# Denominators of a linear attention on 32 rows a block: one reciprocal a tile, spread over the channels by TensorE

### What is the reference?

```python
def attn(x, wqkv, wo):              # x: 32 sequences, 256 tokens, 128 channels; 16 heads of 8 channels
    q, k, v = split(x @ wqkv)       # q and k through relu, then split into heads
    kv = cumsum(k[..., :, None] * v[..., None, :], axis=tokens)
    num = einsum('bhnd,bhnde->bhne', q, kv)
    den = einsum('bhnd,bhnd->bhn', q, cumsum(k, axis=tokens))[..., None] + 1e-5
    return merge_heads(num / den) @ wo

x = x + layernorm(attn(layernorm(x), wqkv, wo))
x = x + layernorm(four_expert_layers(layernorm(x), ...))   # 4 layers, 4 experts, top 2
```

### What does the change do?

`den` becomes 128x128. For each block of 128 tokens, a narrow matrix `head_of` (two columns a head, 32 in all) makes 32 rows of denominators, so the four blocks stand beneath each other on 128 partitions. One reciprocal of 128x128 makes `drec`. Four products with the 0/1 matrix `spread` copy each row to the 8 channels of its head, into `ps_b`, and ScalarE copies that to `rec`. The reciprocal stands ahead of the second mask; the products stand after the routing products of the tile; the next tile's query product, which also writes `ps_b`, waits for ScalarE's copy.

```diff
--- before.py
+++ after.py
@@ -158,6 +158,7 @@
         a_cum, a_qc, a_den_ps, a_den, a_rec = sem("a_cumk"), sem("a_qcumk"), sem("a_den_psum"), sem("a_den"), sem("a_rec")
         a_s_ps, a_s = sem("a_scores_psum"), sem("a_scores")
         a_num = sem("a_num_psum")
+        a_drec, a_rec_ps = sem("a_den_reciprocal"), sem("a_rec_psum")
         a_y = sem("a_y")
         a_o_ps, a_o, a_on = sem("a_o_psum"), sem("a_o"), sem("a_o_normed")
         a_x1 = sem("a_x1")
@@ -339,7 +340,9 @@
             x1 = asb("x1", [P, NT * TILE])
             w1s = asb("w1s", [P, E * F])
             w1all = asb("w1all", [P, (L - 1) * E * F])
-            den, yT = asb("den", [P, TILE]), asb("yT", [P, TILE])
+            den, yT = asb("den", [P, P]), asb("yT", [P, TILE])
+            head_of, spread = asb("head_of", [P, HEADS, 2]), asb("spread", [P, TILE])
+            drec = asb("drec", [P, P])
             rec = asb("rec", [P, TILE])
             zero = asb("zero", [P, ROWS * W // P // ZEROS])
             blank = asb("blank", [P, P])
@@ -434,6 +437,7 @@
                 g = nc.gpsimd
                 g.memset(zero[:], 0.0)
                 g.memset(ident[:], 0.0)
+                g.memset(spread[:], 0.0)
                 g.memset(causal128[:], 1.0)
                 g.memset(headbd[:], 1.0)
                 g.memset(ones[:], 1.0)
@@ -443,6 +447,8 @@
                 pool.wait_ge(s_pool0, 1)
                 g.affine_select(out=ident[:], in_=ident[:], compare_op=ALU.not_equal, fill=1.0, base=0,
                                 pattern=[[-1, P]], channel_multiplier=1)
+                g.affine_select(out=spread[:], in_=spread[:], compare_op=ALU.not_equal, fill=1.0, base=0,
+                                pattern=[[-32, NB], [-2, HEADS], [0, HD]], channel_multiplier=1)
                 g.affine_select(out=causal128[:], in_=causal128[:], compare_op=ALU.is_ge, fill=0.0, base=0,
                                 pattern=[[1, P]], channel_multiplier=-1)
                 g.affine_select(out=headbd[:], in_=headbd[:], compare_op=ALU.is_ge, fill=0.0, base=0,
@@ -582,16 +588,12 @@
                     dve.wait_ge(a_cum, t + 1)
                     v.tensor_tensor(qcumk[:], qT[par][:], cumk[:], ALU.mult).then_inc(a_qc, 1)
 
-                def reciprocal(t, part):
-
-                    if part == 0:
-                        dve.wait_ge(a_den, t + 1)
-                        if not isinstance(t, int) or t > 0:
-                            dve.wait_ge(a_y, t)
-                    c = slice(part * P, (part + 1) * P)
-                    last = v.reciprocal(rec[:, c], den[:, c])
-                    if part == NB - 1:
-                        last.then_inc(a_rec, 1)
+                def reciprocal(t):
+
+                    dve.wait_ge(a_den, t + 1)
+                    if not isinstance(t, int) or t > 0:
+                        dve.wait_ge(a_rec_ps, t)
+                    v.reciprocal(drec[:], den[:]).then_inc(a_drec, 1)
 
                 def mask(t, b, fresh):
                     if not fresh:
@@ -656,25 +658,22 @@
                     mask(t, 0, not prev)
                     if nxt:
                         x_norm(t + 1, n)
+                    reciprocal(t)
                     mask(t, 1, not prev)
-                    reciprocal(t, 0)
                     if prev:
                         o_stats(t - 1, m)
                     mask(t, 2, False)
-                    reciprocal(t, 1)
                     if prev:
                         make_x1(t - 1, m)
                         x1_stats(t - 1, m + 1)
                     mask(t, 3, False)
                     if nxt:
                         q_cumk(t + 1, 1 - par)
-                    reciprocal(t, 2)
                     if nxt:
                         make_state(t + 1, 1 - par, 0)
                         make_state(t + 1, 1 - par, 1)
                     if prev:
                         make_u(t - 1, m + 1)
-                    reciprocal(t, 3)
                     if split_in(t) is not None:
                         split(split_in(t))
 
@@ -685,6 +684,7 @@
                 dve.wait_ge(s_const, 1)
                 for c in range(2):
                     v.tensor_copy(causal[c * C:(c + 1) * C, :], causal128[c * C:(c + 1) * C, c * C:(c + 1) * C])
+                v.tensor_copy(head_of[:], headbd[:].rearrange("p (h e) -> p h e", e=HD)[:, :, 0:2])
                 v.reduce_sum(jmask[:], headbd[:].rearrange("p (r j e) -> p j r e", r=R, j=JR)[:, :, :, 0], axis=AX.X).then_inc(s_pool2, 1)
                 q_cumk(0, 0)
                 make_state(0, 0, 0)
@@ -719,6 +719,11 @@
                         act.wait_ge(a_on, t)
                     a.activation(o_sb[:], ps_b[:], ACT.Identity).then_inc(a_o, 1)
 
+                def spread_rec(t):
+                    act.wait_ge(a_rec_ps, t + 1)
+                    wait(act, a_y, t)
+                    a.activation(rec[:], ps_b[:], ACT.Identity).then_inc(a_rec, 1)
+
                 def rows_T(t):
 
                     act.wait_ge(z_uT_ps, t - 1)
@@ -767,6 +772,8 @@
                     if 0 <= t - 1 < NT:
                         copy_o(t - 1)
                     logits_and_counts(t)
+                    if t < NT:
+                        spread_rec(t)
                     if t + 1 < NT:
                         evacuate(t + 1, (t + 1) % 2)
                     if split_in(t) is not None:
@@ -799,8 +806,8 @@
                     spread_q(par, range(3, JR)).then_inc(a_qx, 1)
                     act.wait_ge(a_den_ps, t + 1)
                     if not isinstance(t, int) or t > 0:
-                        act.wait_ge(a_rec, t)
-                    a.activation(den[:], ps_a[:], ACT.Identity, bias=epsc[:, 0:1]).then_inc(a_den, 1)
+                        act.wait_ge(a_drec, t)
+                    a.activation(den[:], ps_a[:, 0:P], ACT.Identity, bias=epsc[:, 0:1]).then_inc(a_den, 1)
 
                 act.wait_ge(s_pool0, 1)
                 evacuate(0, 0)
@@ -886,8 +893,7 @@
                         last.then_inc(s_b1late_ps, 1)
 
                 def qk(t):
-                    if not isinstance(t, int) or t > 1:
-                        pe.wait_ge(a_o, t - 1)
+                    wait(pe, a_rec, t)
                     pe.wait_ge(a_xT, t + 1)
                     mm(ps_b[:], wqkv_sb[:, 0:D], xnT[:], start=True, stop=True).then_inc(a_q_ps, 1)
                     mm(ps_a[:], wqkv_sb[:, D:2 * D], xnT[:], start=True, stop=True).then_inc(a_k_ps, 1)
@@ -919,7 +925,18 @@
                 def denominator(t):
                     pe.wait_ge(a_qc, t + 1)
                     pe.wait_ge(a_state, t * 2 + 2)
-                    mm(ps_a[:], headbd[:], qcumk[:], start=True, stop=True).then_inc(a_den_ps, 1)
+                    if t == 0:
+                        pe.wait_ge(s_pool2, 1)
+                    for b in range(NB):
+                        last = mm(ps_a[32 * b:32 * b + 32, 0:P], head_of[:].rearrange("p h e -> p (h e)"), qcumk[:, blk(b)], start=True, stop=True)
+                    last.then_inc(a_den_ps, 1)
+
+                def spread_rec(t):
+                    wait(pe, a_o, t)
+                    pe.wait_ge(a_drec, t + 1)
+                    for b in range(NB):
+                        last = mm(ps_b[:, blk(b)], spread[:, blk(b)], drec[:], start=True, stop=True)
+                    last.then_inc(a_rec_ps, 1)
 
                 def scores(t, par, b, fresh):
                     if b == 0:
```

### Where does the old version spend its time?

The page is one execution under the profiler, slowest core; times in us unless marked ns, Lnnn a source line. Parts: engine busy times, 40 slices in busy tenths (PEclk is TensorE's granted clock), DMA queues, the critical chain, the costliest instruction groups (busy, mean ns, idle before and its releaser), DMA issues.

```text
span 1567.2 us, 36962 instructions
## 1 busy us (share of the span) xinstructions
PE 1402.8 (90%) x11037; PEld 1099.1 (70%) x11037; DVE 1247.6 (80%) x3763; ACT 1012.2 (65%) x1643; POOL 1072.3 (68%) x1871
## 2 busy tenths in 40 slices
PE   6999999998689999999899999989999998878991
PEld 4666666566567877777787777868777876766770
DVE  6988778888369888798888879888788998766782
ACT  4444344452367777777677777767777787877881
POOL 2256556676787777487677747767785778888666
PEclk9998798998699999999999999999999999998995
DMA  7974565641667876666787766678776767865642
GB/s 282 400 266 138 214 253 192 242 169 32 155 193 220 258 226 207 188 193 184 211 254 225 222 182 200 191 202 256 214 226 186 213 186 204 207 184 141 179 103 20
DMA packets 181108, 314.10 MB, mean 200 GB/s; under 512 B 37568, under 2 KB 117808, under 8 KB 180528
## 3 DMA queue, kind: packets, MB, share of 16 engines
q1 hardware_dynamic: 159408, 288.27, 58.9%
q0 software_dynamic: 21504, 23.48, 6.3%
HBM read 205.20 MB, written 113.72 MB: 203 GB/s over the span
## 4 chain that ended last, share of the span: by engine, by line
PE 38%; DVE 13%; issue 12%; POOL 7%; ACT 4%; DMA 0%; POOLq 0%; DVEq 0%; ACTq 0%
PE ps_h L1838 5%; PE ps_h L1840 5%; PE ps_h L1839 5%; PE ps_y L1852 5%; PE ps_y L1854 5%; PE ps_y L1853 5%; PE ps_q L1871 5%; POOL out_dram L1330 2%; PE ps_t L1825 2%; DVE row L1543 2%; DVE hl L1480 2%; DVE pbn L1486 1%; ACT hh L1412 1%; DVE row L1517 1%; POOL xh L1292 1%
## 5 line engine op out<-in xcount | busy, mean ns | idle before, releaser
L1406 ACT ACTIVATE hg<-ps_h,bb 128x512 f32<-128x512 f32 x592 | 394.3, 683 | 247.6 <-PE ps_h L1840 246.3
L1480 DVE TENSOR_TENSOR hl<-hg,hh 128x1024 fp32r<-128x1024 f32 x296 | 364.4, 1231 | 109.1 <-ACT hh L1412 108.3
L1412 ACT ACTIVATE hh<-hg 128x1024 fp32r<-128x1024 f32 x296 | 313.4, 1059 | 8.0 <-PE ps_y L1854 1.9
L1321 POOL DMA_INDIRECT regions<-nrow,posi x192 | 230.1, 1198 | 84.6 <-issue 45.7
L1838 PE MATMUL ps_h<-xTh,w1b 128*128 128x512 f32 x592 | 258.8, 437 | 1.5 <-DVE xTl L1496 1.4
L1840 PE MATMUL ps_h<-xTh,w1b 128*128 128x512 f32 x592 | 237.7, 402 | 0.0
L1852 PE MATMUL ps_y<-hh,w2b 128*128 128x512 f32 x592 | 237.3, 401 | 0.0
L1839 PE MATMUL ps_h<-xTl,w1b 128*128 128x512 f32 x592 | 236.8, 400 | 0.0
L1854 PE MATMUL ps_y<-hh,w2b 128*128 128x512 f32 x592 | 235.0, 397 | 0.0
L1853 PE MATMUL ps_y<-hl,w2b 128*128 128x512 f32 x592 | 234.4, 396 | 0.0
L1292 POOL TENSOR_SCALAR xh<-row,prs,pnmr 128x128 f32<-128x128 f32 x336 | 223.6, 696 | 5.4
(11 more groups left out here) (280 smaller groups left out, 2633.2 us busy)
## 6 DMA issues: line engine op xcount, KB each, us to landing
w1b<-w_split SPq DMA_DIRECT2D x148, 512.0 KB, 4.2
w2b<-w_split SPq DMA_DIRECT2D x148, 512.0 KB, 4.6
regions<-zero SPq DMA_DIRECT2D x14, 4326.0 KB, 24.3
row<-regions SPq DMA_DIRECT2D x84, 294.0 KB, 4.2
w_split<-wst SPq DMA_DIRECT2D x32, 512.0 KB, 4.9
wr<-in_L_ffn_w_dram SPq DMA_DIRECT2D x32, 256.0 KB, 4.8
regions<-regions SPq DMA_DIRECT2D x24, 294.0 KB, 4.2
x<-in_L_attn_x_dram SPq DMA_DIRECT2D x16, 256.0 KB, 3.4
```

Source lines behind the costliest of these rows:

```text
L1321: g.indirect_dma_start(out=regions[layer % 2], out_offset=bass.IndirectOffsetOnAxis(ap=posi[r % 2][:, b:b + 1], axis=0), in_=nrow[r % 2][: ...
L1406: a.activation(hg[c // 2 % PAIRS][:, c % 2 * TILE:(c % 2 + 1) * TILE], ps_h[c % BANKS][:], ACT.Gelu, bias=bb[h % BBUFS][:, c % FC:c % FC + ...
L1412: a.activation(hh[j % PAIRS][:], hg[j % PAIRS][:], ACT.Identity).then_inc(hi, 1)
L1480: v.tensor_tensor(hl[n][:], hg[n][:], hh[n][:].bitcast(F32), ALU.subtract).then_inc(lo, 1)
```

### How long did it take before?

| | |
|---|---|
| median of three runs | 1565.96 us (1562.68 to 1569.14) |
| span of the profiled execution (the program gives no other time for it) | 1567.2 us |
| mean granted TensorE clock | 0.939 |
| TensorE matmul busy | 1402.8 us (90%) |
| VectorE busy | 1247.6 us (80%) |
| ScalarE busy | 1012.2 us (65%) |
| GpSimd busy | 1072.3 us (68%) |

### What did the forecast say?

VectorE and TensorE were taken to alternate as the attention stage's limit. About 13 tiles at 2.2 us save 29 us, less 1 or 2 us for constants: 1538 us, between 1520 and 1557 us.

### What happened to the run time?

New time over old: 0.9955, so close to no change.

The changed kernel takes 1561.83 us (median of 9 runs, 1558.41 to 1568.45) against 1569.14 us (9 runs, 1562.68 to 1577.62). The ratio is 0.9955 with a 95% interval of 0.9933 to 0.9977: faster by about 7 us, where 28 us were forecast, and outside the range given. The profiled execution took 1561.15 us. The expert stage's first product starts at 409.00 us instead of 417.08 us, so the 8.1 us by which the profiled span is shorter all come from the attention.

The account below looks back on a forecast made before the run.

Parts of the forecast that it names:

- VectorE and TensorE take turns at being the limit: Attention stage, the first 400 us or so: the two engines alternate as the limit; the change takes 2.8 us a tile off VectorE.
- The division was late because two reciprocals stood behind the last mask: Turn between attention tiles: VectorE's queued reciprocals start the next tile late; TensorE stalls 1.56 us for the division, 1.24 for a mask.
- A tile goes from some 24 us to 21.8 us, in about 13 tiles: Attention tiles: about 13 tiles gain 2.2 us each, 29 us; the first tiles gain less.
- The terms for TensorE: Each attention tile: four added products cost 1.16 us, narrow denominators give back 0.3 to 0.8, new chain waits 0.5 to 1.
- The wait for the new chain of reciprocal and spread: TensorE in each attention tile: the chain starts about when TensorE reaches it, so 0.5 to 1 us of waiting is allowed.
- The constants: Start of the kernel: the added constants cost 1 or 2 us.
- Fewer stalls can only help the clock: TensorE's granted clock, 0.79 where it is kept waiting and 1.00 later: fewer stalls can only raise it; no size given.

### Why was the prediction wrong?

**The main cause.** The 28 us forecast became 7 us because the stalls to be won back lay at four turns of tiles and not at every one, and there they hung far more on the weight split (ScalarE writes a rounded half of an expert weight, VectorE the rest) than on the reciprocals. With VectorE's half of the split moved behind the second mask of the next tile, the changed kernel took 1546.14 us instead of 1561.83 us, and the old kernel with all its reciprocals 1549.39 us instead of 1569.0 us. In the other tiles little was to be won: the change took 2.8 us a tile off VectorE, but seven intervals from division to division at either side of those turns (tiles 0 to 3 and 10 to 14, the plain ones) took 145.6 us instead of 145.3 us. TensorE nearly fills such a tile by itself: it is busy for 20.06 of 20.4 us in one of them, and without the four new products the seven still took 142.6 us.

**VectorE and TensorE take turns at being the limit.** Right, and nearer to a tie than was said. With three reciprocals put back into an unread tile, the changed kernel took 1569.04 us, as long as before the change; with the four spreading products and their copy left out, it took 1558.0 us. With VectorE's load as before, the rest of the change makes the seven plain intervals 5.7 us longer (145.3 to 151.0 us) and the seven from tile 3 to tile 10 6.3 us shorter (180.1 to 173.8 us), which comes to nothing; VectorE's relief then takes 5.4 us off the plain ones, about what the rest of the change had added, and 2.7 us off the others.

**The division was late because two reciprocals stood behind the last mask.** This is the step that failed. The prediction read a wait of 1.56 us for the division, and 1.24 us for a mask behind it, from one tile and counted on such stalls in 13. The reciprocals stood in every tile of the old kernel, but TensorE waited for the division at only four of the fifteen turns, those of the tiles with a weight split: 2.27, 1.83, 1.82 and 1.56 us. There the division stands at the end of a chain: the copy to `den` on ScalarE, ScalarE's half of the split, VectorE's half, the division. After the change these waits are 0, 1.23, 1.21 and 1.23 us, and the wait of 1.24 us for the mask stayed. (At the first of them TensorE came later itself: its clock was 0.57 from 124 to 128 us, and its scores took 3.41 us in place of 1.95 us.) With the split moved in the old kernel, none of the four waits is left, with the reciprocals where they were.

The reciprocals had a small part in it, by another way than the prediction's. VectorE was idle for 1.94 us between the last reciprocal and its half of the split, but the copy to `den` had waited for that reciprocal. From the starts of these copies I estimate 0.7, 0.3, 0.3 and 0.04 us for this at the four turns; the shorter copy gave another 0.32 us (0.37 us in place of 0.69 us) at each.

**A tile goes from some 24 us to 21.8 us, in about 13 tiles.** Mis-sized on the side of before. The 24.2 us came from a count of reciprocals over 200 us that held mostly slow tiles. From division to division the plain tiles already took 20.0 to 21.4 us; only the seven intervals from tile 3 to tile 10, 23.9 to 27.3 us each, had anything to give, and they gave 9.0 us in place of 13 times 2.2 us.

**The terms for TensorE.** The spread, 1.16 us in the estimate, takes 1.06 us at full clock to the next instruction's start; the denominators give back 0.69 us (0.43 in place of 1.12 us), within the 0.3 to 0.8 us expected. The wait for the new chain of reciprocal and spread was put at 0.5 to 1 us a tile; the trace shows three such waits in the whole attention, of 0.82, 0.46 and 1.20 us. The constants cost 0.5 us at the start (first transposes at 8.58 us instead of 8.08 us), not 1 or 2 us.

**Fewer stalls can only help the clock.** It held for the change, and it is what most of the gain consists of. A microsecond at half clock loses nearly half a microsecond of TensorE's work (the spread takes 1.99 us there and 1.06 us at full clock). From 55 to 31 us at half clock between the first and the last division is then some 11 us; TensorE's idle time there fell from 19.1 to 14.1 us; fifteen tiles with 0.37 us more work (1.06 less 0.69 us) take 5.5 us back. The sum is an estimate of some 11 us, and the trace has 10.0 us (341.9 to 331.9 us between these divisions); 0.8 us of delay ahead of the first division and 1.1 us behind the last take that to the 8.1 us of the profiled span. What the sentence left out is that there was more to get there than in the reciprocals.

The Trainium skill says in "Perfetto Trace Analysis", section Identifying the Most-Contended Engine, that matmul busy share is not a good measure of how close a kernel is to its roofline, the least time its work can take. The trace agrees: over the two tiles from 174.4 to 224.2 us of the changed kernel TensorE's matmuls are busy for 47.35 of 49.8 us at a clock of 0.86 and then 0.93, and with the split moved two tiles of the same matmuls take 42.2 us at a clock of 1.00.

### What carries over to other kernels?

Before an engine's lateness is put down to an instruction, look at every turn for the wait and follow what released each step: the division was late at four turns of fifteen, and 1.94 us of idleness between the last reciprocal and the weight split said that VectorE's own work was not the direct cause. Idleness alone does not clear the instruction ahead of it, as another engine may have waited for that. Take a stage's period from one tile to the next, not from a count over a stretch that mixes plain and slow tiles. When two engines are within a microsecond a tile of each other, work taken off the one is worth only the distance to the other, and work handed to the other comes off that.

### What did the hardware show that was not expected?

Four products with 128x32 stationary columns and 128 moving columns, each on its own 32 columns of the array, took 0.43 us together, while one product of 512 moving columns over all 128 columns took 1.12 us at the same full clock. The Trainium skill says in "TensorEngine Tiling (Array Packing)", section Tiling Modes, that the array can be used as four independent 128x32 tiles; these times agree with it.

Taking products away from TensorE did not give their time back: with the four spreading products left out, the intervals from tile 3 to tile 10 were 1.9 us longer in sum and half clock went from about 31 to 45 us. And with the weight split moved, intervals of the same work lasted 21.2 us at a clock of 1.00 and 23.3 us at 0.93, the latter with only 0.55 us of idle time shown ahead of TensorE's instructions; what made the clock fall in that one stays open. In the nine runs of the changed kernel the time goes with the clock as well: the fastest had mean clocks of 0.949 to 0.952 (1558.41 to 1559.55 us), the slowest 0.943 (1568.45 us).
